# Between the first attention and the first MLP, two tiles taken one by one

## What was changed

The counts of the semaphores of the norms and updates (`f_*`, `u_*`) are doubled, so that a single tile can count one and a piece two. The first two tiles are then taken one by one: statistics, power, add, statistics, power, norm, turn, copy, subtract. Their norm is done by ScalarE as `x * rstd + shift`, with the shift `-mean * rstd` from GpSimd. The turns of the four tiles go to banks 2, 3, T0 and T1. On VectorE the joining of the codes of step 4 (`codes_join`) and the low part of step 2 (`dequant_lo(2)`) come later, on GpSimd the shifts of the updates do, and TensorE's filling matmuls and first MLP products are ordered anew.

```diff
+        def turned_early(t):
+            return ps[:, (2, 3, T0, T1)[t], 0:D].rearrange("p (k c) -> p k c", k=KC)
...
             for U in range(2 * NG):
                 attention_turn(U)
-            keep_clock(5)
-            pe.wait_ge(S["u_added"], 1)
-            front(FB)
+
+            def early_turn(t):
+                pe.wait_ge(S["f_xn"], 2 * FB + t + 1)
+                for k in range(KC):
+                    last = pe.transpose(turned_early(t)[:, k, :], xn[:, t // PT, t % PT, k * P:(k + 1) * P], ident[:])
+                last.then_inc(S["f_turned"], 1)
+
+            keep_clock(3)
+            early_turn(0)
+            keep_clock(1, width=PW)
+            early_turn(1)
+            keep_clock(1)
...
-            pe.wait_ge(S["f_lo"], FB + 1)
-            mlp_pre(0, first, False, ((0, ""),))
-            pe.wait_ge(S["u_added"], 2)
-            front(FB + 1)
-            mlp_pre(0, first, False, ((1, ""),))
-            mlp_pre(1, first, False)
-            pe.wait_ge(S["f_lo"], FB + 2)
+            pe.wait_ge(S["f_lo"], 2 * (FB + 1))
+            mlp_pre(0, first, False)
+            pe.wait_ge(S["u_added"], 2 * 2)
+            early_turn(2)
+            mlp_pre(1, first, False, ((0, ""),))
+            early_turn(3)
+            mlp_pre(1, first, False, ((1, ""),))
+            pe.wait_ge(S["f_lo"], 2 * (FB + 2))
             mlp_pre(0, rest)
             mlp_pre(1, rest)
...
                 if n == 0:
-                    pe.wait_ge(S["u_added"], 4)
+                    pe.wait_ge(S["u_added"], 2 * 4)
...
             dequant_hi(3)
-            front(FB)
-            front(FB + 1)
+
+            def early_norm(t):
+                act.wait_ge(S["f_shift"], t + 1)
+                act.wait_ge(S["f_turned"], 2 * (FB - 1))
+                act.activation(xn[:, 0, t, :], x[:, t, :], ACT.Identity, scale=frstd[:, 0, t:t + 1],
+                               bias=fshift[:, t:t + 1]).then_inc(S["f_xn"], 1)
+
+            def early_hi(t):
+                act.wait_ge(S["f_turned"], 2 * FB + t + 1)
+                act.activation(xh[0][:, :, tokens(t)], turned_early(t), ACT.Copy).then_inc(S["f_hi"], 1)
+
+            early_norm(0)
+            early_hi(0)
+            early_norm(1)
+            early_hi(1)
+            early_hi(2)
+            early_hi(3)
             pack(AHEAD)
...
             scale(0)
-            codes(EARLY)
-            update_stats(UA, "u_turned", 1)
-            update_stats(UA + 1, "u_turned", 2)
-            add_and_stats(UA, FB)
+            codes_spread(EARLY)
+
+            def early_update(t):
+                dve.wait_ge(S["u_turned"], 2)
+                dve.bn_stats(ustats[:, 0, t, 0:6], update_source(UA)[:, t, :]).then_inc(S["u_stats"], 1)
+                dve.wait_ge(S["u_stats"], t + 1)
+                dve.bn_aggr(umv[:, 0, t, :], ustats[:, 0, t, :]).then_inc(S["u_mv"], 1)
+
+            def early_add(t):
+                dve.wait_ge(S["u_rstd"], t + 1)
+                dve.scalar_tensor_tensor(x[:, t, :], update_source(UA)[:, t, :], urstd[:, 0, t:t + 1], x[:, t, :],
+                                         ALU.mult, ALU.add).then_inc(S["u_added"], 1)
+
+            def early_stats(t):
+                dve.wait_ge(S["u_added"], t + 1)
+                dve.wait_ge(S["f_mv"], 2 * FB)
+                dve.wait_ge(S["f_xn"], 2 * (FB - 1))
+                dve.bn_stats(fstats[:, 0, t, 0:6], x[:, t, :]).then_inc(S["f_stats"], 1)
+                dve.wait_ge(S["f_stats"], 2 * FB + t + 1)
+                dve.bn_aggr(fmv[:, 0, t, :], fstats[:, 0, t, :]).then_inc(S["f_mv"], 1)
+
+            def early_lo(t):
+                dve.wait_ge(S["f_hi"], 2 * FB + t + 1)
+                dve.tensor_tensor(xl[0][:, :, tokens(t)], turned_early(t), xh[0][:, :, tokens(t)].bitcast(F32),
+                                  ALU.subtract).then_inc(S["f_lo"], 1)
+
+            def later_norm(t):
+                dve.wait_ge(S["f_rstd"], 2 * (FB + 2))
+                dve.wait_ge(S["f_turned"], 2 * FB)
+                dve.tensor_scalar(xn[:, 1, t - PT, :], x[:, t, :], fmv[:, 1, t - PT, 0:1], frstd[:, 1, t - PT:t - PT + 1],
+                                  ALU.subtract, ALU.mult).then_inc(S["f_xn"], 1)
+
+            early_update(0)
+            early_update(1)
+            update_stats(UA + 1, "u_turned", 4)
+            early_add(0)
+            early_stats(0)
+            early_add(1)
+            early_stats(1)
             update_add(UA + 1)
-            front_norm(FB)
-            dve.wait_ge(S["u_added"], UA + 2)
+            early_lo(0)
+            dve.wait_ge(S["u_added"], 2 * (UA + 2))
             front_stats(FB + 1)
-            front_lo(FB)
-            front_norm(FB + 1)
+            early_lo(1)
+            later_norm(2)
+            later_norm(3)
+            codes_join(EARLY)
+            early_lo(2)
+            early_lo(3)
             dequant_lo(2)
-            front_lo(FB + 1)
-            update_stats(UA + 2, "u_turned", 3)
-            update_stats(UA + 3, "u_turned", 4)
+            update_stats(UA + 2, "u_turned", 6)
+            update_stats(UA + 3, "u_turned", 8)
...
-            updates(UA)
-            front(FB)
+            def early_update_rstd(t):
+                pool.wait_ge(S["u_mv"], t + 1)
+                pool.tensor_tensor(urstd[:, 0, t:t + 1], umv[:, 0, t, 1:2], neghalf[:, 0:1], ALU.pow) \
+                    .then_inc(S["u_rstd"], 1)
+
+            def early_rstd(t):
+                pool.wait_ge(S["f_mv"], 2 * FB + t + 1)
+                pool.wait_ge(S["f_xn"], 2 * (FB - 1))
+                pool.tensor_tensor(frstd[:, 0, t:t + 1], fmv[:, 0, t, 1:2], neghalf[:, 0:1], ALU.pow) \
+                    .then_inc(S["f_rstd"], 1)
+                pool.wait_ge(S["f_rstd"], 2 * FB + t + 1)
+                pool.tensor_scalar(fshift[:, t:t + 1], fmv[:, 0, t, 0:1], frstd[:, 0, t:t + 1], -1.0,
+                                   ALU.mult, ALU.mult).then_inc(S["f_shift"], 1)
+
+            early_update_rstd(0)
+            early_update_rstd(1)
+            update_rstd(UA + 1)
+            early_rstd(0)
+            early_rstd(1)
             front(FB + 1)
+            update_shift(UA)
+            update_shift(UA + 1)
             pool.wait_ge(S["dq_lo_v"], 2)
             dequant_lo(EARLY - 1)
             dequant(EARLY)
```

More of the change, by code:

```diff
@@ L89, in build_program @@
         frstd, top = place("frstd", [P, 2, PT], F32, top)
+        fshift, top = place("fshift", [P, PT], F32, top)
         ustats, top = place("ustats", [P, 2, PT, 9], F32, top)
@@ L265, in build_program @@
                  "idle_ready half_ready wa_hi wa_lo "
-                 "eps_ready f_stats f_mv f_rstd f_xn f_turned f_hi f_lo "
+                 "eps_ready f_stats f_mv f_rstd f_shift f_xn f_turned f_hi f_lo "
                  "u_turned u_stats u_mv u_rstd u_shift u_off u_added g_stats g_mv g_rstd g_added g_shift g_off h_stats h_mv h_rstd h_xn h_turned h_hi h_lo x_shifted end_stats end_mv end_rstd end_mean end_centred end_added "
@@ L383, in front @@
             def front(F):
-                pe.wait_ge(S["f_xn"], F + 1)
-                turn_piece(T0 + F % 2, xn[:, F % 2]).then_inc(S["f_turned"], 1)
+                pe.wait_ge(S["f_xn"], 2 * (F + 1))
+                turn_piece(T0 + F % 2, xn[:, F % 2]).then_inc(S["f_turned"], 2)
             def attention_turn(U):
@@ L396, in attention_turn @@
                         last = pe.transpose(update_source(UA + U)[:, t, k * P:(k + 1) * P], qT[:, k, at:at + P], ident[:])
-                last.then_inc(S["u_turned"], 1)
+                last.then_inc(S["u_turned"], 2)
             pe.wait_ge(S["idle_ready"], 1)
@@ L426, in _ @@
                     if n == 0:
-                        pe.wait_ge(S["f_lo"], 2 * g + 1)
+                        pe.wait_ge(S["f_lo"], 2 * (2 * g + 1))
                         project(g, i, m, bank, first)
-                        pe.wait_ge(S["f_lo"], 2 * g + 2)
+                        pe.wait_ge(S["f_lo"], 2 * (2 * g + 2))
                         project(g, i, m, bank, rest).then_inc(S["proj"], 1)
@@ L434, in _ @@
                     if g == 0 and n == 3:
-                        pe.wait_ge(S["f_lo"], 2)
+                        pe.wait_ge(S["f_lo"], 2 * 2)
                         front(2)
@@ L441, in _ @@
             keep_clock(1)
-            pe.wait_ge(S["f_lo"], 4)
+            pe.wait_ge(S["f_lo"], 2 * 4)
             for U in range(2 * NG):
                 attention_turn(U)
-            keep_clock(5)
-            pe.wait_ge(S["u_added"], 1)
-            front(FB)
+            def early_turn(t):
[8 more added lines that the diff above has]
+            keep_clock(1)
             def mlp_pre(n, w=slice(0, GW), done=True, halves=((0, "pre_ready"), (1, "up_ready"))):
@@ L485, in _ @@
                 if n + 2 == FC:
-                    pe.wait_ge(S["f_lo"], FB + 4)
+                    pe.wait_ge(S["f_lo"], 2 * (FB + 4))
                 if n + 2 < NG * FC:
@@ L575, in _ @@
             pe.wait_ge(S["wc_lo"], 2)
```

(76 more changed lines are left out.)

## What the kernel has to compute

```python
x = x + layernorm(L0_attn(layernorm(x)))   # qn * sum(kn * v): q scaled by one number per column
x = x + layernorm(L0_ffn(layernorm(x)))    # gelu(x Wg) * (x Wu), then Wd; 4-bit weights, 2048 wide
x = x + layernorm(L1_attn(layernorm(x)))
x = x + layernorm(L1_ffn(layernorm(x)))    # 8 experts, top 2
```

## Where the time went without the edit

| | before |
|---|---|
| time, median of 3 (lowest to highest) | 262.09 us (261.33 to 263.07) |
| the profiled execution's own time | 262.33 us |
| its span on the slowest core | 260.5 us |
| TensorE matmul busy | 245.5 us (94%) |
| VectorE busy | 180.0 us (69%) |
| ScalarE busy | 126.4 us (49%) |
| GpSimd busy | 94.2 us (36%) |

### Its profile

One profiled execution on the slowest core, in us unless ns is written; L12 is line 12 of the kernel. 1 busy time (PEld: TensorE's weight loads), 2 busy tenths in 40 slices (PEclk: granted clock), 3 DMA queues, 4 the chain that ended last, 5 costly groups with the idle time before them and its releaser, 6 DMA issues.

```text
span 260.5 us, 4123 instructions; the slowest of 8 cores (258.4 to 260.5 us)
## 1 busy us (share of the span) xinstructions
PE 245.5 (94%) x1471; PEld 210.9 (81%) x1471; DVE 180.0 (69%) x410; ACT 126.4 (49%) x236; POOL 94.2 (36%) x121
## 2 busy tenths in 40 slices
PE   7999698999999999999998999999999979999993
PEld 5878448888888888888887888889887648999993
DVE  4779888988989855417796342548964686547765
ACT  1679922566464543423604334653444464565323
POOL 3257556776777740004390001801300251510003
PEclk9999999999999999999999999999999999999999
DMA  5864300133230005000000049000000000000002
GB/s 145 217 175 125 121 0 5 60 120 94 91 94 28 3 7 194 3 0 0 3 0 0 0 135 322 7 3 0 0 0 3 0 0 4 0 0 3 0 0 83
DMA packets 8355, 13.30 MB, mean 51 GB/s; under 512 B 1392, under 2 KB 7424, under 8 KB 8080
## 3 DMA queue, kind: packets, MB, share of 16 engines
q1 hardware_dynamic: 8336, 13.05, 16.3%
HBM read 12.52 MB, written 0.52 MB: 50 GB/s over the span
## 4 chain that ended last, share of the span: by engine, by line
PE 76%; DVE 6%; ACT 6%; DMA 5%; issue 3%; SPq 1%; POOL 0%; DVEq 0%; POOLq 0%
PE ps L363 23%; PE ps L365 23%; PE ps L364 22%; DMA pk<-packed 3%; PE ps L373 2%; DMA x<-x_in 1%; PE ps L379 1%; PE ps L643 1%; DVE xn L989 1%; ACT qT L804 1%; PE ps L518 1%; ACT ps L769 1%; ACT ps L763 1%; PE ps L557 1%; ACT xh L736 1%
## 5 line engine op out<-in xcount | busy, mean ns | idle before, releaser
L363 PE MATMUL ps<-xl,wfh 128*128 128x512 f32 (+1 forms) x136 | 52.5, 386 | 2.7 <-DVE xl L997 1.4
L364 PE MATMUL ps<-xh,wfh 128*128 128x512 f32 (+1 forms) x136 | 51.8, 381 | 0.0
L365 PE MATMUL ps<-xh,wfl 128*128 128x512 f32 (+1 forms) x136 | 51.7, 380 | 0.0
L823 ACT ACTIVATE hh<-hid 128x512 fp32r<-128x512 f32 x32 | 20.3, 634 | 48.9 <-DVE hid L1154 48.9
L1160 DVE TENSOR_TENSOR hl<-hid,hh 128x512 fp32r<-128x512 f32 x32 | 29.6, 924 | 15.5 <-ACT hh L823 15.5
L365 PE MATMUL ps<-wfh,hl 128*128 128x256 f32 x128 | 36.2, 283 | 0.0
L364 PE MATMUL ps<-wfh,hh 128*128 128x256 f32 x128 | 36.2, 283 | 0.0
L363 PE MATMUL ps<-wfl,hh 128*128 128x256 f32 x128 | 36.0, 281 | 0.0
L1513 POOL TENSOR_TENSOR weight<-code,sc 128x384 f32<-128x384 fp8e4 x32 | 32.2, 1027 | 9.2 <-DVE code L1056 9.2
L1154 DVE TENSOR_TENSOR hid<-hid,ps 128x512 f32<-128x512 f32 x32 | 21.6, 676 | 19.6 <-PE ps L365 12.3
L363 PEld LDWEIGHTS ps<-xl,wfh 128*128 128x128 f32 x136 | 25.6, 188 | 7.5 <-DVE xl L997 1.7
(11 more groups left out here) (211 smaller groups left out, 560.3 us busy)
## 6 DMA issues: line engine op xcount, KB each, us to landing
pk<-packed SPq DMA_DIRECT2D x16, 192.0 KB, 2.5
sc<-scales SPq DMA_DIRECT2D x16, 192.0 KB
w1raw<-w SPq DMA_DIRECT2D x1, 1408.0 KB, 8.6
w2raw<-w SPq DMA_DIRECT2D x1, 1408.0 KB, 12.1
x<-x_in SPq DMA_DIRECT2D x4, 256.0 KB, 4.3
wcraw<-wl SPq DMA_DIRECT2D x1, 1024.0 KB, 6.2
waraw<-wqkv SPq DMA_DIRECT2D x3, 256.0 KB, 4.9
out<-x SPq DMA_DIRECT2D x4, 128.0 KB, 1.8
```

Of the source, the lines that this page charges most:

```text
L363: pe.matmul(dst, ah, bl, start=start and k == 0, stop=False, skip_group_check=not group_check)
L364: pe.matmul(dst, ah, bh, start=False, stop=False, skip_group_check=not group_check)
L365: last = pe.matmul(dst, al, bh, start=False, stop=stop and k == n - 1, skip_group_check=not group_check)
L823: act.activation(hh[n % SLOTS][:], hid[par][:], ACT.Copy).then_inc(S["hid_hi"], 1)
```

## Timing with the edit

The kernel now needs 1.1% more time.

The changed kernel takes 265.25 us (median of 4), against 262.58 us for the kernel before, measured beside it. One execution of each ran in a slower state, at a lower granted clock (287.84 and 289.69 us), so the ratio is that of the other three, whose medians are 264.58 and 262.09 us. It is 1.0113, 95% interval 1.0078 to 1.0148, or about 3.0 us slower. The profiled execution took 264.57 us.

The account below looks back on a forecast made before the run. TensorE was taken to bound the kernel, busy 245.5 of 260.5 us. About +1.4 us at the first down product, not won back later, was discounted a little: 262.1 + 1.2 = 263.3 us, range 260.9 to 264.8.

Parts of the forecast that it names:

- the late operation and the wait of GpSimd and VectorE behind it: MLP start: dequant_lo(2) moves behind the last residual, GpSimd waits for it, VectorE's third-piece add waits for GpSimd's first power.
- the wrong wait for the last one: The forecast's last wait: TensorE's first down product waiting for VectorE's add of the fourth piece, about +1.4 us.
- about +1.4 us at the first down product: TensorE's first down product waits for the fourth-piece add, done near 50.5; it began at 49.15 before.
- near 50.5: Forecast end of VectorE's fourth-piece add, after the third-piece add and first hidden-layer residual, about 2.4 us together.
- The delay itself: VectorE's dequant_lo(2) moves from 40.68 to behind the last residual, about 42.8, and ends near 43.75.
- The rest of the GpSimd chain: GpSimd after dequant_lo(2): 1.85 us, 1.72 us and two powers of together 1.37 us, from about 43.8 to 48.8.
- The first hidden product: On VectorE, about 0.6 us later, using up the 1.0 us earlier start before the third gate product.
- The earlier start: TensorE's first MLP product starts near 39.2 instead of 40.17, about 1.0 us earlier, through a shorter head.
- this gain would not reach the end: The 1.0 us gained at the MLP's start was doubted to last; if it held, the kernel would take 261.1 us.

## Review

### Why the prediction was half right: the direction held, the loss was sized too small

**The main cause.** The change puts VectorE's `dequant_lo(2)`, the low part of weight step 2, behind the last residual of the tiles. It then starts 2.55 us later, counted from the start of the attention's last factor, as all distances here (12.61 us against 10.06). GpSimd waits for it before it makes the next weights, then the powers of the last two updates, then its next subtraction; VectorE waits 1.84 us for the first power, and its shift of codes ends only 0.07 us behind that subtraction; its second hidden product comes 2.53 us later, and so does TensorE's gate product of MLP chunk 3. With this one operation put back and all tile-by-tile work kept, chunk 3 starts at 19.98 us (before 19.92, changed 22.45), and the kernel is 0.7 us instead of 3.0 us slower than before. With this one operation moved back in the kernel before, and nothing else, chunk 3 starts at 22.05 us and the kernel is 1.8 us slower. With GpSimd's 1.85 us subtraction made ahead of its wait in the changed kernel, chunk 3 starts 1.67 us earlier, and the kernel is 1.8 us slower than before. The prediction was 263.3 us with a range up to 264.8 and a chance of 0.08 for slower by over 1%; 265.25 us was measured, a ratio of 1.0113 to the kernel before. It had the late operation and the wait of GpSimd and VectorE behind it right; it took the wrong wait for the last one, and so its sum was too small.

**Where the sum stopped.** The prediction put the loss at "about +1.4 us at the first down product" and ended there. Measured, the first down product comes 20.37 - 18.37 = 2.00 us later. The 0.6 us between are three small terms: the last add ended 0.25 us later than "near 50.5" (49.60 in the changed kernel, which is 50.75 on the clock of the kernel before); the product starts 0.22 us behind the add; and it started at 48.99 before, not at 49.15, which is the time of the chain view. The larger miss, and the step that failed, is that this product is not the last wait of the stage: the second hidden product has to be done before chunk 3, and it stands in VectorE's queue behind both adds and the shift of codes. Before the change it ended 0.06 us ahead of chunk 3's start, so every delay of it counts in full, and chunk 3 lost 2.53 us. The first down product, in contrast, had slack: before the change the last add ended at 48.19 and the product started at 48.99 in the timeline. The sum was taken at a wait with 0.8 us of slack, and the one behind it had none.

**The delay itself.** `dequant_lo(2)` was forecast to start 2.1 us later (at 42.8 instead of 40.68) and started 2.55 us later. The rest of the GpSimd chain was sized well: 1.85, 1.71 and 1.39 us against 1.85, 1.72 and 1.37 before. The first hidden product, forecast about 0.6 us later, came 0.89 us later (15.38 us against 14.49); with GpSimd's subtraction made ahead of its wait it was just as late (15.38 us), and chunk 3 was still 0.86 us later than before.

**The earlier start.** The first product of the MLP was forecast 1.0 us earlier and came 0.56 us earlier. One term of it was ScalarE's norm of a tile, which the prediction did not price by itself; it takes 0.60 us for 256 elements, against 0.38 us for the copy of a tile. Which terms make up the missing 0.4 us is not shown, because the forecast gave only their sum. The Trainium skill's page "ScalarE: Activation LUTs", section "What ACT_TABLE_LOAD costs", gives 186 ns with immediate scale and bias, 93 ns for each per-partition pointer operand, and 0.833 ns per element; as an estimate from this page, two pointers and 256 elements make 0.585 us, and the trace agrees with 0.59 and 0.60.

**Why the earlier start was worth nothing.** The forecast that this gain would not reach the end was right, and the reason goes further than it said. With the order put back, the first product is still 0.56 us earlier and chunk 3 is not: it starts when the second hidden product is done, and that product hangs on GpSimd and VectorE, not on when TensorE began. TensorE's rows showed no gap here in the kernel before, but the chain of the other engines ran level with it.

**What stays open.** Of the 3.0 us, 0.57 us are lost behind chunk 4, in small steps spread over the later stages. The two other kernels with tile-by-tile work (one operation put back; GpSimd's subtraction made early) lose 0.50 and 0.44 us there as well; the kernel before with only the moved operation loses 0.12. From chunk 4 to VectorE's last add of the kernel the three lose 0.45 or 0.46 us, and that one 0.01. So it goes with the tile-by-tile code, but no run here tells what in it, and each kernel has one profiled execution. The prediction put nothing for the later stages; this is a second term that it missed.

### What to carry to other kernels

A busiest engine without idle time does not prove that the other engines have slack: look for the end of the operation that releases each of its stages, and take the distance to that stage's start (here 0.06 us, which is no slack at all). When an operation is moved back in one queue, follow it through every queue that waits for it, up to the last wait of the stage and not to the first one that is hit. An earlier start is worth what the slowest chain beside it allows.

### What the runs showed of the hardware

VectorE's shift of the codes (128x96) takes 0.20 us when GpSimd does not work beside it, at the head of the stage in both kernels, but 1.07 us behind the last add before the change and 1.03 us after it. In both cases it ends 0.07 us behind the end of GpSimd's subtraction that ran beside it; on all cores of all five kernels it is 0.05 to 0.08 us. This shift stands between the last add and the second hidden product, so about 0.85 us of it lie ahead of that product in both kernels; it was not counted when the prediction was made. The Trainium skill's page "SBUF — State Buffer", section "SBUF: two separate sides", says that VectorE and GpSimd share one port pair as an exclusive lock, which a VectorE operation takes in a 2-port mode or with two SBUF inputs, and that the later one blocks until the first one's instruction is done. The ends of the shift agree with such a lock. But the shift has one input, the rows do not show its mode, and no run here took the subtraction away, so the lock is not shown to be the cause.

GpSimd's subtraction of 768 elements took 1.83 to 1.89 us in the stage of the change in most places. It took 2.26 us in the changed kernel at 48.23, where it started beside VectorE's residual and add, and 2.27 us at the same place in the kernel before with `dequant_lo(2)` moved.
